# Moving three small blocks in TensorE's queue: the first row sums and the first two up products

**Profile.** One profiled execution on the slowest core, in us unless ns is written; L12 is line 12 of the kernel. 1 busy time (PEld: TensorE's weight loads), 2 busy tenths in 40 slices (PEclk: granted clock), 3 DMA queues, 4 the chain that ended last, 5 costly groups with the idle time before them and its releaser, 6 DMA issues.

```text
span 41.8 us, 1112 instructions
## 1 busy us (share of the span) xinstructions
PE 35.7 (85%) x377; PEld 24.9 (59%) x377; DVE 28.0 (67%) x51; ACT 27.8 (66%) x72; POOL 30.3 (73%) x38
## 2 busy tenths in 40 slices
PE   0999989999999999999999999999999955992000
PEld 0997775665876675748755865565698422670000
DVE  2000240744591969998999997799999899999000
ACT  0194413237799979997997599798799689960000
POOL 3200060648299999999999999898999999997100
PEclk9999999999999999999999999999999999999985
DMA  0297999999999998200660600910840660495791
GB/s 0 51 270 162 326 306 314 349 335 384 364 349 419 397 405 296 76 4 14 237 251 14 237 16 27 407 74 8 341 161 0 278 239 0 188 388 198 288 390 61
DMA packets 4406, 9.02 MB, mean 216 GB/s; under 512 B 1008, under 2 KB 1456, under 8 KB 4400
## 3 DMA queue, kind: packets, MB, share of 16 engines
q1 hardware_dynamic: 3872, 8.49, 55.1%
q10 hardware_dynamic: 528, 0.46, 3.5%
HBM read 4.75 MB, written 4.19 MB: 214 GB/s over the span
## 4 chain that ended last, share of the span: by engine, by line
PE 38%; POOL 32%; issue 14%; ACT 5%; POOLq 2%; DVE 0%
POOL out_sb L171 22%; PE down_ps L504 10%; POOL down_sum L164 8%; PE xT_ps L487 8%; PE down_ps L453 7%; PE up_ps L541 7%; PE down_ps L517 4%; ACT xT L237 3%; POOLq L43 2%; POOL chunk_sum L187 2%; PE up_ps L475 2%; ACT ub_part L263 1%; PE up_ps L458 1%; ACT act_sum L253 0%; DVE warm_sb L333 0%
## 5 line engine op out<-in xcount | busy, mean ns | idle before, releaser
L171 POOL TENSOR_TENSOR out_sb<-out_sb,ub_part 128x512 f32<-128x512 f32 x14 | 17.7, 1279 | 0.3
L263 ACT ACTIVATE ub_part<-ub,act_sum 128x256 f32<-128x256 f32 x29 | 13.1, 498 | 0.1
L373 DVE TENSOR_TENSOR up_ps<-up_ps,ug 128x512 f32<-128x512 f32 x14 | 9.5, 697 | 2.3 <-ACT act_sum L253 2.1
L237 ACT ACTIVATE xT<-xT_ps 128x512 f32<-128x512 f32 (+1 forms) x11 | 8.7, 786 | 3.2 <-PE xT_ps L487 2.9
L187 POOL TENSOR_TENSOR chunk_sum<-xT 128x256 f32<-128x256 f32 (+1 forms) x6 | 5.5, 911 | 6.4 <-ACT xT L237 6.3
L504 PE MATMUL down_ps<-xT,dp_sb 128*64 128x128 f32 (+1 forms) x88 | 9.7, 344 | 0.1
L383 DVE SCALAR_TENSOR_TENSOR out_sb<-x_sb,up_ps 128x512 f32<-128x512 f32 x14 | 9.4, 681 | 0.3
L541 PE MATMUL up_ps<-up_sb,act 64*128 64x257 f32 x56 | 8.9, 413 | 0.0
L164 POOL TENSOR_TENSOR down_sum<-scaled 128x128 f32<-128x128 f32 (+1 forms) x11 | 6.3, 580 | 0.8 <-DVE scaled L352 0.5
L504 PEld LDWEIGHTS down_ps<-xT,dp_sb 128*64 128x64 f32 x88 | 5.4, 144 | 2.4 <-DVE scaled L352 0.7
L487 PEld LDWEIGHTS xT_ps<-ident,x_sb 64*128 64x128 f32 x128 | 5.6, 143 | 1.7 <-issue 1.1
(11 more groups left out here) (41 smaller groups left out, 19.1 us busy)
## 6 DMA issues: line engine op xcount, KB each, us to landing
x_sb<-in_x SPq DMA_DIRECT2D x5, 512.0 KB, 7.5
out<-out_sb SPq DMA_DIRECT2D x4, 512.0 KB, 2.9
out<-out_sb SPq DMA_DIRECT2D x7, 256.0 KB, 2.0
x_sb<-in_x SPq DMA_DIRECT2D x6, 256.0 KB, 4.6
out<-out_sb ACTq DMA_DIRECT2D x1, 256.0 KB, 2.1
up_sb<-in_L_cond_up_project ACTq DMA_DIRECT2D x2, 64.0 KB, 3.6
up_cond<-in_L_cond_up_gamma SPq DMA_DIRECT2D x1, 128.0 KB, 4.0
up_cond<-in_L_cond_up_beta SPq DMA_DIRECT2D x1, 128.0 KB, 3.8
```

The lines of the kernel that those rows point to most:

```text
L171: nc.gpsimd.tensor_tensor(out_sb[:, tiles, :], out_sb[:, tiles, :], ub_part[:, BY_POOL.index(n) % UB_SLOTS], ALU.add).then_inc(out_ready, 1)
L237: nc.scalar.activation(xT[:, g % 2, 0:2 * cols].rearrange("d (m r p) -> d r m p", r=2, p=HALF), xT_ps[:, :, 0:cols].rearrange("d r (m p) - ...
L263: nc.scalar.activation(ub_part[:, i % UB_SLOTS, j, :], ub[:, :], ACT.Copy, scale=act_sum[:, n, j:j + 1]).then_inc(ub_part_ready, 1)
L373: nc.vector.tensor_tensor(scaled_to, block_ps, ug[:, :].unsqueeze(1).to_broadcast([P, 2, D]), ALU.mult).then_inc(ug_part_ready, 1)
```

**Old kernel.**

- time, median of 3 runs: 43.39 us (43.39 to 45.05)
- profiled execution, its own time: 43.73 us
- its span: 41.8 us
- TensorE (PE) busy: 35.7 us, 85%
- GpSimd (POOL) busy: 30.3 us, 73%
- VectorE (DVE) busy: 28.0 us, 67%
- ScalarE (ACT) busy: 27.8 us, 66%
- chain that ended last, by engine: PE 38%, POOL 32%, issue 14%, ACT 5%

**Reference program.**

```python
dg, db = cond @ down_gamma, cond @ down_beta      # (64, 64)
ug, ub = cond @ up_gamma, cond @ up_beta          # (64, 256)
w_down = down_project[None] * dg[:, None] + db[:, None]
act = relu(einsum('bsd,bdh->bsh', x, w_down))
w_up = up_project[None] * ug[:, None] + ub[:, None]
out = x + (einsum('bsh,bhd->bsd', act, w_up) + x)
```

**Modification.** Only the order of TensorE's blocks changes. row_sums(0) moves from behind ug_rows to directly behind down_product(0), ahead of the transposes of group 1. up(0) moves ahead of the transposes of group 2 and of ub_rows. up(1) moves ahead of the transposes of group 4. The other engines' queues stay as they are.

```diff
             transpose_x(0)
             coef_rows()
             down_product(0)
+            row_sums(0)
             transpose_x(1)
             ug_rows()
-            row_sums(0)
             down_product(1)
             row_sums(1)
+            up(0)
             transpose_x(2)
             ub_rows()
-            up(0)
             transpose_x(3)
             down_product(2)
             row_sums(2)
+            up(1)
             transpose_x(4)
-            up(1)
             down_product(3)
             row_sums(3)
             transpose_x(5)
```

**After the run.** Change in run time: +3.4%.

The changed kernel took 45.08 us (median of 6 runs, 44.78 to 46.51), the kernel before 43.66 us on the same chips (median of 6, 43.39 to 45.05). The ratio is 1.034, 95% interval 1.030 to 1.038: slower, by about 1.5 us. Some executions of any of these kernels are up to 1.5 us longer, and in the four experiments where such a one was profiled TensorE's products are slower up to about 10 us, so the ratios leave these executions out and the rows of those four are compared only as distances within one stretch.

A forecast was written before the change was run, and what follows sets the result against it. TensorE hardly rests and GpSimd is full from about 17 us, so a delay reaching it by then stays. The down_sum of group 4 comes 1.0 to 1.2 us late: 43.39 + 1.05 = 44.45 us, range 43.7 to 44.85.

The forecast's parts named there:

- the first up product waits for the relu: TensorE after the row sums of group 1: up(0) stands next and waits about 0.4 us for the relu of group 0.
- The slip of the transposes of group 2: TensorE behind up(0): these transposes start near 10.25 us instead of 8.91, a slip of 1.3 us.
- 0.75 us late: TensorE, transposes of group 3: they start near 11.3 us instead of 10.56, after the copy behind group 2's transposes.
- about 0.2 us of slack: TensorE ahead of the transposes of group 5: spare time that takes back some of the 1.2 us slip at group 4.
- the ub product fills the wait for the copy and costs nothing: TensorE behind the transposes of group 2: the ub product fills the 0.6 us copy and no longer costs time.
- GpSimd gives nothing back behind 17 us: GpSimd from the down_sum of group 4, 1.0 to 1.2 us late: no gap behind it to catch up in.
- The way to the other side: Before 17 us: waits absorb early slips, earlier up(1) brings output tiles sooner, 0.4 us or less is left: 43.6 us.

**Why the prediction was right in its direction and too small.**

The main cause: the first up product was put ahead of the transposes of group 2. TensorE then waits 0.42 us for the relu of group 0 and computes the product, and these transposes start at 10.11 us instead of 8.84. They head a chain (transposes, ScalarE's copy, transposes) in which only part of the lost time comes back. With this product alone put back, the changed kernel fell from 1.034 to 1.0105 of the time before (0.9996 to 1.0214); moved alone it made the kernel 1.0136 (1.0045 to 1.0226), and cost 0.75 us in the trace. The second up product, put ahead of the transposes of group 4, cost 0.42 us in the trace; moved alone it gave 1.0128 (1.0057 to 1.0199). That the first is the larger rests on the traces and on the run with it put back; the ratios of the two moved alone don't tell them apart.

The prediction was 44.45 us, 1.05 us more than before, with 44.85 as its upper bound. Measured were 45.08 us and a ratio of 1.034, which is 1.49 us, or 1.38 us in the trace at the place where GpSimd takes over. 0.27 us of the miss in absolute time is the base: 43.39 us was the median of the first three runs, 43.66 us that of six. That alone does not excuse it, as 1.034 of 43.39 us is 44.87. The mechanism was right; the rest is in the sizes of its terms.

- That the first up product waits for the relu: right, predicted 0.4 us, measured 0.42. The number was met by luck in part: both the relu (9.53 us, not 9.75) and the row sums of group 1 ahead of the product (9.15, not 9.35) ended earlier than forecast. With the relu not awaited (the product fed with the identity tile) the ratio fell from 1.034 to 1.0198 (1.0114 to 1.0281). The Trainium skill, TensorE: Matmul & The Clock Gate, section The mechanism, has matmuls start and end strictly in program order; the trace agrees, as the ready transposes of group 2 stood idle behind the waiting product from 9.16 to 9.58 us.
- The slip of the transposes of group 2: predicted 1.34 us, measured 1.27 (from 8.84 to 10.11). Here errors cancelled: 0.24 us from the row sums (put at 0.44), 0.50 from the wait (put at 0.4, and its idle time is 0.42) and 0.53 from the product until the transposes start (put at 0.49). The 0.24 us compares uneven executions, as the down product ahead took 1.08 us in the kernel before and 0.66 us after; the row sums moved alone gave 1.0029 (0.9952 to 1.0107), which leaves their cost open between nothing and 0.47 us.
- **The step that failed: what the waits further on take back, "0.75 us late" for the transposes of group 3 and "about 0.2 us of slack" ahead of those of group 5.** TensorE's timeline has the starts of the transposes of groups 3, 4 and 5, first in the kernel before:

```profile
10.40 0.41 PE L487 MATMUL xT_ps<-ident,x_sb 64*128 64x64 f32 x8
...
11.59 0.71 PE L487 MATMUL xT_ps<-ident,x_sb 64*128 64x64 f32 x16
...
13.53 0.71 PE L487 MATMUL xT_ps<-ident,x_sb 64*128 64x64 f32 x16
```

Then in the kernel after:

```profile
11.30 0.47 PE L487 MATMUL xT_ps<-ident,x_sb 64*128 64x64 f32 x8 [0.15 <-ACT xT L237]
...
13.04 0.66 PE L487 MATMUL xT_ps<-ident,x_sb 64*128 64x64 f32 x16
...
14.91 0.71 PE L487 MATMUL xT_ps<-ident,x_sb 64*128 64x64 f32 x16 [0.40 <-ACT xT L237]
```

They are 0.90, 1.45 and 1.38 us late, where 0.75, 1.2 and about 1.0 were forecast. The start in the kernel after was forecast well (11.3 us). The start before was not: 10.56 is the end of the first up product, and the transposes had started at 10.40, before its last products ended, so 0.15 us less came back. The second up product ahead of the transposes of group 4 then added 0.55 us with the slightly longer block of group 3, not 0.49. And the slack ahead of group 5 was read as 0.23 us, from the end of the copy (13.36) to the 13.59 of the chain; the transposes had started at 13.53, and TensorE starts 0.14 us behind a copy even where it waits for it (14.77 to 14.91), which leaves 0.03. With a block of group 4 that was 0.05 us shorter (0.66 against 0.71) the slip went from 1.45 only to 1.38 us, and the down_sum of group 4 is 1.38 us late where 1.0 to 1.2 were forecast.

- That the ub product fills the wait for the copy and costs nothing: right. With it ahead of the first up product the distance from the transposes of group 2 to GpSimd's down_sum of group 4 stayed at 8.26 us, and the wait that it had filled grew from 0.15 to 0.78 us.
- That GpSimd gives nothing back behind 17 us: right. From its down_sum of group 4 to its last piece are 21.10 to 21.11 us in the kernels before and after and in all six variants that were run.
- The way to the other side, that the earlier second up product lets VectorE bring out output tiles sooner: it did not. VectorE's product of that pair with ug started at 13.53 us before and at 14.93 after, as it waits for ScalarE's act_sum, which follows the copy of group 4 in ScalarE's queue.

**What to carry to other kernels.**

In an engine's queue, put first what heads the longest chain over other engines, and let the work that nobody waits for yet fill the waits. An item that is moved forward is priced with three terms: the wait for its own input, its duration, and each wait that it opens further on. A wait costs a little more than the idle time that the timeline gives it: 0.50, 0.22 and 0.47 us for 0.42, 0.15 and 0.40 here. Then subtract the slack, and read it from the starts in the timeline and not from the chain, which lists a block only from the end of the block ahead. Last look for the first engine without gaps: a delay that reaches it stays in the time in full.

**What the runs showed of the hardware.**

The same eight products of group 0 (128x128 in float32) took 422 ns each at the median in the profiled execution of the kernel before, and their weight loads 230 ns; in that of the kernel after they took 273 and 136 ns. The granted clock stands at 1.00 (2.4 GHz) in that stretch of both. So the granted clock did not tell these two stretches apart: only the durations of equal instructions did. The Trainium skill, TensorE: Matmul & The Clock Gate, section Seeing it yourself, warns that the trace's clock events on trn2 have been observed to be unreliable; the 1.00 beside both 422 and 273 ns fits the warning and does not prove it. Why the two executions differ is not shown by any run here.

The block of eight 64x64 transposes of group 3 has 0.24 us of the chain in the kernel before, where TensorE ran on, and 0.47 us in the kernel after, where it started behind a wait. Most of the difference is not time that the block took: its own rows are 0.41 and 0.47 us long, and before it started at 10.40 us, 0.16 ahead of the end of the up product (10.56). The weight loads before:

```profile
10.18 0.48 PEld L487 LDWEIGHTS xT_ps<-ident,x_sb 64*128 64x128 f32 x8
```

The first weight load ran 0.22 us ahead of the first transpose before, beside the up product; behind the wait it started at 11.27 us, 0.03 ahead of the transpose. The Trainium skill, TensorE: Matmul & The Clock Gate, in its first table, says that TensorE's queue pulls weight loads ahead of matmuls in flight; the 10.18 us beside an up product that ran until 10.56 agrees. Three waits cost 0.07 to 0.08 us more than their idle time, measured from the start of the block ahead of the wait to the start of the block behind it: from the row sums of group 1 to the first up product 0.87 us with the wait (0.42 us idle) and 0.37 to the next block without; from the ub product to the transposes of group 3 0.85 us (0.15 idle), to the next block without a wait 0.63; from the row sums of group 3 to the transposes of group 5 0.79 us (0.40 idle) and 0.32 without. How much of this comes from the weight loads, no run here took apart.
